# Reading the sample weights of a multiply from SBUF in pieces instead of from PSUM, in five stages of a fused network

### What does this kernel compute?

```python
def tap(xi, yi, w):
    valid = (xi >= 0) & (xi < Wi) & (yi >= 0) & (yi < Hi)
    idx = jnp.clip(yi, 0, Hi - 1) * Wi + jnp.clip(xi, 0, Wi - 1)
    v = jnp.take_along_axis(flat, idx.reshape(B, 1, -1), axis=2)
    v = v.reshape(B, Cc, *xi.shape[1:])
    return v * (w * valid.astype(img.dtype))[:, None]
return tap(x0, y0, (1 - wx) * (1 - wy)) + tap(x0 + 1, y0, wx * (1 - wy)) \
     + tap(x0, y0 + 1, (1 - wx) * wy) + tap(x0 + 1, y0 + 1, wx * wy)
...
samp = _grid_sample(img, sg)                       # 9 points per pixel and group
dout = (samp * mr).sum(-1)
...
# the layers, one after the other
x = x + _L0_conv_ref(_gn(x), ...)
x = x + _L1_conv_ref(_gn(x), ...)
x = x + _L2_conv_ref(_gn(x), ...)
x = x + _L3_conv_ref(_gn(x), ...)
```

### Which lines change?

The table that names the stages in which weights go through PSUM loses F1, F2, L1, "L1 last" and L2b. In these stages `stream.apart` becomes false: no copy to PSUM per tile, and four multiplies of 128x576 that read `wt` in SBUF in place of one of 128x2304 that reads `wps` in PSUM. A1, A2, L2a and the tiles done outside these stages stay as they were.

```diff
-        APART = ("A1", "A2", "F1", "F2", "L1", "L1 last", "L2a", "L2b")
+        APART = ("A1", "A2", "L2a")
```

### What does the profiler show before the change?

The page is one execution under the profiler, slowest core; times in us unless marked ns, Lnnn a source line. Parts: engine busy times, 40 slices in busy tenths (PEclk is TensorE's granted clock), DMA queues, the critical chain, the costliest instruction groups (busy, mean ns, idle before and its releaser), DMA issues.

```text
span 8380.5 us, 44469 instructions
## 1 busy us (share of the span) xinstructions
PE 3991.4 (48%) x11406; PEld 2045.9 (24%) x11406; DVE 5139.6 (61%) x4208; ACT 1177.8 (14%) x1767; POOL 4444.9 (53%) x4683
## 2 busy tenths in 40 slices
PE   6133241341454635542454535532565655329798
PEld 3121121221121213321222213321222233214453
DVE  6667766675566656664566646655666566563545
ACT  2000100001111001111111001111110011112245
POOL 2666666665665665555666665556655555560000
PEclk8566665675677757776777757776777777669899
DMA  4442533533333232245333322245332223441137
GB/s 131 129 129 87 167 112 105 161 106 118 117 108 101 90 94 88 93 145 160 108 106 107 95 90 85 94 149 163 121 105 94 78 93 100 152 151 40 48 110 221
DMA packets 529646, 954.09 MB, mean 114 GB/s; under 512 B 268544, under 2 KB 325632, under 8 KB 513408
## 3 DMA queue, kind: packets, MB, share of 16 engines
q0 software_dynamic: 221184, 604.27, 23.4%
q1 hardware_dynamic: 308352, 348.52, 13.0%
HBM read 792.21 MB, written 160.24 MB: 114 GB/s over the span
## 4 chain that ended last, share of the span: by engine, by line
issue 30%; another core or an unknown queue 25%; PE 17%; DVE 17%; ACT 2%; DMA 1%; POOL 1%; ACTq 1%; DVEq 1%; SPq 1%; POOLq 0%
PE PS L829 17%; DVE ring L1648 6%; DVE dbuf L1654 4%; ACT img L1281 2%; POOL ring L451 1%; DVE sm L2182 1%; ACTq L1354 1%; DVE sm L2175 1%; DVE img L2186 1%; DMA wa_sb<-in_wa 0%; DVE img L2012 0%; DMA img<-d_dram 0%; DVE img L2128 0%; DVE cb L1715 0%
## 5 line engine op out<-in xcount | busy, mean ns | idle before, releaser
L451 POOL DMA_INDIRECT ring<-table,idx_stage x4608 | 4426.9, 961 | 2981.0 <-DVE dbuf L1654 1533.2
L1654 DVE TENSOR_REDUCE dbuf<-ring 128x64 f32<-128x2304 f32 x512 | 2071.6, 4046 | 84.5 <-issue 38.4
L829 PE MATMUL PS<-img,wb_sb 128*128 128x512 f32 (+1 forms) x3264 | 1644.1, 664 | 997.8 <-issue 349.6
L1648 DVE TENSOR_TENSOR ring<-ring,PS 128x2304 f32<-128x2304 f32 x480 | 1223.1, 2548 | 117.4 <-DMA ring<-table,idx_stage 99.5
L829 PE MATMUL PS<-img,wa_sb 128*128 (+2 forms) x2812 | 934.9, 646 | 622.9 <-issue 475.2
L829 PEld LDWEIGHTS PS<-img,wb_sb 128*128 128x128 f32 x3264 | 689.0, 216 | 1918.9 <-issue 1552.2
L829 PEld LDWEIGHTS PS<-img,wa_sb 128*128 128x128 f32 (+1 forms) x2812 | 377.0, 169 | 1151.4 <-issue 1113.7
L2012 DVE SCALAR_TENSOR_TENSOR img<-PS,params,img 128x512 f32<-128x512 f32 x256 | 179.9, 744 | 574.4 <-ACT img L1281 502.9
L829 PE MATMUL PS<-wb_sb,img 128*128 128x512 f32 x512 | 328.0, 803 | 362.2 <-issue 142.4
L829 PE MATMUL PS<-wa_sb,cb 128*128 128x256 f32 (+1 forms) x992 | 253.0, 421 | 504.7 <-issue 269.0
L1281 ACT ACTIVATE img<-PS,sm 128x512 f32<-128x512 f32 x384 | 247.2, 681 | 1316.3 <-remote 670.1
(11 more groups left out here) (247 smaller groups left out, 3361.7 us busy)
## 6 DMA issues: line engine op xcount, KB each, us to landing
ring<-table,idx_stage POOLq DMA_INDIRECT x4608
table<-cb SPq DMA_DIRECT2D x64, 512.0 KB
img<-y_dram SPq DMA_DIRECT2D x64, 512.0 KB
q_dram<-img SPq DMA_DIRECT2D x32, 1024.0 KB
img<-q_dram SPq DMA_DIRECT2D x28, 1024.0 KB
img<-in_x SPq DMA_DIRECT2D x8, 2048.0 KB
y_dram<-cb SPq DMA_DIRECT2D x64, 256.0 KB
img<-in_x SPq DMA_DIRECT2D x32, 512.0 KB
```

The lines of the kernel that those rows point to most:

```text
L451: nc.gpsimd.indirect_dma_start(out=ring[:, g, p * CORNERS * GC:(p + 1) * CORNERS * GC], out_offset=None, in_=tab[b], in_offset=bass.Indire ...
L829: return nc.tensor.matmul(o, l, r, start=start, stop=stop, **kw)
L1648: last = vec.tensor_tensor(rg, rg, weights.unsqueeze(2).to_broadcast([P, n, GC]), ALU.mult)
L1654: vec.tensor_reduce(dbuf[:, j, g * GC:(g + 1) * GC], ring[:, g, :].rearrange("p (k c) -> p c k", c=GC), AX_X, ALU.add).then_inc(sem("ring_ ...
```

### What were the times without the change?

| | |
|---|---|
| time, median of 3 runs | 8418.08 us (8399.2 to 8427.95) |
| the profiled execution's own time | 8382.34 us |
| its span | 8380.5 us |
| granted TensorE clock, mean | 0.716 |
| VectorE busy | 5139.6 us (61%) |
| GpSimd busy | 4444.9 us (53%) |
| TensorE busy | 3991.4 us (48%) |
| ScalarE busy | 1177.8 us (14%) |

### What was predicted before the run?

GpSimd's gathers and VectorE's multiply and sum were taken to share the pace; 50 to 60 us of GpSimd's and 15 to 20 of VectorE's gave about 72 us on 8418: 8490 us, range 8435 to 8550.

### What happened to the run time?

Run time stayed within half a per cent, up by 0.44%.

| | before | after |
|---|---|---|
| time, median of 28 runs each, same chip in turns | 8395.34 us (8356.12 to 8427.95) | 8429.42 us (8386.97 to 8454.85) |
| ratio, with its 95% interval | | 1.0044 [1.0031, 1.0056] |
| span of the profiled execution | 8380.5 us | 8393.5 us |
| granted TensorE clock, mean | 0.716 | 0.713 |

The change makes the kernel 0.44% slower, 34 us by the medians. The forecast had 72 us on a base of 8418; its direction held, its size was twice the measured one, and 8429 lies just under the range.

A forecast was written before the change was run, and what follows sets the result against it.

The forecast's parts named there:

- the pieces lengthen the gathers issued beside them: Changed stages: each multiply starting while gathers are issued lengthens two, in the pair shown to 1.53 and 1.03 from 0.95 us.
- 0.55 us a unit of added gather time: Gathers of the changed stages: two lengthened per multiply, about 0.55 us per unit, 140 us for 256 units.
- VectorE's term: VectorE in the changed stages: pieces add 256 x 0.21, dropped copy and wait save 64 x 0.42, about 27 us more.
- the 15 to 20 us that the forecast had reach the end: VectorE's share of the added time: 15 to 20 of about 27 us lengthens the kernel.
- The step that failed: Feed-forward's 96 units mostly hide GpSimd's delay; of the other 160 units' 88 us most reaches the end, at stage-closing barriers.
- The forecast's own rival: Whole run: GpSimd's delay falls into 1533 us of ring waits, dropped copy shortens tile starts; about 8415 us; within 0.3%: 0.18.
- a GpSimd term: GpSimd's lengthened gathers in the changed stages: 50 to 60 us of the added time reaches the end.

The follow-up runs named there:

- the longer delay: Kernel before, with four small GpSimd writes one after the other in the middle of the nine gathers of 256 units: 8238.31 us, ratio 0.9819 [0.9797, 0.9842].

### Why the forecast had the direction and not the size

**The main cause.** The kernel is slower (8429.42 against 8395.34 us, ratio 1.0044 [1.0031, 1.0056]) because the feed-forward F2 takes longer under the new timing of VectorE and GpSimd, mostly in longer waits for TensorE, and not because GpSimd has more to do. With the change in F2 and the rotated convolution alone the kernel took 8501.71 us, ratio 1.0072 [1.0050, 1.0094]; with it everywhere else alone 8429.08 us, ratio 0.9983 [0.9963, 1.0003] (before, on that chip: 8444.51 us). In the two traces with the change in F2 its three stages took 1617 and 1646 us, in four without it 1566 to 1591; the rotated convolutions took 1061 and 1038 against 1036 to 1046 us. VectorE's waits of 15 us or more before the feed-forward's line 2012 were 13 and 16 (332 and 341 us) against 3 to 8 (50 to 164 us), and in both traces of the original pair each of them ends 1.3 to 1.5 us after a semaphore that only TensorE raises. The cost takes TensorE's full work: with part of its matmuls left out in both kernels no such wait was left, and the change made the kernel faster, 8235.98 against 8322.49 us.

How much of the 34 us this explains is less sure than where it lies. In the traces of the original pair F2 grew by 26 us, half of it VectorE's own work and half waiting; the rotated convolutions grew by 24, which no other trace repeats, and the rest of the kernel gave back 38. Cutting the multiply into pieces isn't what starts it: four pieces from PSUM took 0.9995 [0.9978, 1.0013] of the time before. What is left is the reading from SBUF, with the longer gathers it brings, or the copy to PSUM that is dropped with it; the two were not separated.

**What held.** The forecast said that the pieces lengthen the gathers issued beside them, because both inputs of the multiply are now in SBUF. They do: in F2 after the change, gathers of 1.46 and 1.04 us in place of 0.95, and a whole multiply from SBUF holds one for 2.44 us, while pieces from PSUM leave the mean gather at 957 ns.

**Sizes.** The forecast took 0.55 us a unit of added gather time from five units, each of which had gathers under way, and 256 units. The whole run shows 81 us for 244 units, 0.33 us each. VectorE's term was close as work, 32.5 us measured against 27, but the 15 to 20 us that the forecast had reach the end were not seen to do so: pieces from PSUM made VectorE 46 us busier and cost nothing.

**The step that failed.** "The feed-forward's 96 units mostly hide it in GpSimd's idle time; of the other 160 units, 88 us, most should reach the end." A unit here is one tile and group of the sampling, nine gathers. It is the other way round, and adding up delays in this way is wrong. F2, which was to hide its share, is where the time is lost; F1 and the attention's last part, which were to pay, pay nothing (0.9983 [0.9963, 1.0003]). In the rotated convolution GpSimd's extra time was to add up, but that stage was not at GpSimd's pace throughout: with 11.3 us a unit GpSimd needs 45 us for a turn of four units, and in the first two images the kernel before had turns of 29 to 45 us and, between them, four of 64 to 97 us; in the longest TensorE's matmuls came singly and far apart. GpSimd's added time does not reach the end as a sum: 0.83 us a unit added to 256 units (212 us) made the kernel 1.8% faster (0.9817 [0.9796, 0.9838], with 1.0003 [0.9984, 1.0021] for the same loop without the delay), and one whole multiply from SBUF, which lengthens the gathers by 360 us, made it 2.6% faster (8220.89 us, 0.9741 [0.9708, 0.9774]).

**The forecast's own rival** was that GpSimd's delay falls into idle time everywhere and the time stays at about 8415 us. It fits F1 and the attention's last part, and by most traces the rotated convolution. It left out that F2 can lose more time than its engines' added work.

**How the two errors met.** The forecast added a GpSimd term and a VectorE term that the experiments don't find paid as such, and left out the waits in F2. That the sum came within a factor of two is chance.

**What stays open.** What makes TensorE's semaphores late in those waits, and why the small hold-up of the change lengthens the waits where the two largest take them away. A delay of just 0.33 us that does not depend on VectorE was not tried. The gain from the delays of GpSimd is another matter than the cost of the change: with 0.83 us a unit the long waits of F2 are as many as before (8, 172 us) and the kernel is 1.8% faster all the same, and with the longer delay most of the gain lies outside F2 and the rotated convolution.

### What carries over to other kernels?

Where three engines feed each other in a ring, an engine's added time is not a cost before the stage's long waits have been looked at one by one; here waits of 15 us and more, labelled with ScalarE's or a remote name, stood for TensorE. The semaphore that ends such a wait, and who raises it, tells more than the label. Ask of every stage that seems paced by one engine whether each of its turns has that engine's length: turns of 65 and 97 us among turns of 30 to 45 tell of another one. And try the coarser form beside the finer one: one whole multiply with weights from SBUF was 2.6% faster than before, four pieces 0.4% slower, though the whole one adds four times as much to GpSimd's gathers (360 against 81 us).

### What did the runs show of the hardware that was not expected?

**TensorE's matmuls can come far slower than at half rate in stretches.** In the rotated convolution of the first image, the kernel before, timeline of TensorE from 2866 us:

```profile
2866.71 17.40 PE L829 MATMUL PS<-img,wa_sb 128*128 x36 [11.07 <-issue]
...
2915.98 1.01 PE L829 MATMUL PS<-img,wa_sb 128*128 x1 [2.21 <-issue]
2918.78 1.01 PE L829 MATMUL PS<-img,wa_sb 128*128 x1 [1.79 <-issue]
```

The same 36 matmuls take 17.4 us (0.48 us each) in one turn; in a later one they come singly, 2.7 us apart in the mean, each lasting 1.01 us. The granted clock and the engines' busy time in that stretch (columns as above):

```profile
2975.00:3000.00 25.00, 9.20 (x10) 2.60 (x10) 9.91 (x3) 0.00 (x0) 18.97 (x20) 0.50 0.35 105
3000.00:3026.00 26.00, 9.11 (x9) 2.86 (x10) 0.00 (x0) 0.00 (x0) 19.62 (x21) 0.50 0.33 104
```

The granted clock is 0.50, the 1.2 GHz level, against 0.89 in the quick turn. It goes with 1.01 us a matmul, and leaves the 2.7 us from one to the next unexplained. Nothing that the profile names holds the matmuls back ("issue"). It is not GpSimd's gathers alone: the stretch goes on from 3026 to 3041 us, when GpSimd has stopped for want of free slots and VectorE is idle too. With four writes of GpSimd per unit the same stage has, after its first turns, only whole bursts, each after an idle time:

```profile
2865.58 18.13 PE L843 MATMUL PS<-img,wa_sb 128*128 x36 [38.98 <-DVE img L2125]
2919.60 18.42 PE L843 MATMUL PS<-img,wa_sb 128*128 x36 [35.90 <-DVE img L2125]
```

Matmuls recorded singly, 1.2 to 4 us apart for eight or more in a row, fill about 550 us of the kernel before, 600 after, 390 with one write of GpSimd per unit, and 150 to 160 with the four writes and with the whole multiply from SBUF.

**TensorE's semaphores can come long after its matmul records.** In F2's long waits they rose 8 to 30 us after the last record, often two or three together; in one of them three rose within 0.18 us, though their matmuls were recorded 3.4 us apart.

**A VectorE multiply with both inputs in SBUF holds back the issue of an indirect DMA** until the multiply is over: 2.44 us for a gather that met one of 2.56 us, against 0.95; 236 gathers of that kernel took over 2 us, against 3 before. With the second input in PSUM it does not (0.957 us in the mean, pieces or not), nor does the sum over the slot (4.1 us), which has one input.
